# One output batch per half of a block, three halves of stacked keys, and scores in head pairs of both chunks

### What is the reference?

```python
q = (query @ w_q.T).reshape(B, T_q, N_HEADS, HEAD_DIM)          # query: layernorm(x), 256 x 512
k = (kv_source @ w_k.T).reshape(B, T_kv, N_HEADS, HEAD_DIM)     # kv_source: 25088 x 512
v = (kv_source @ w_v.T).reshape(B, T_kv, N_HEADS, HEAD_DIM)
attn = jax.nn.softmax(jnp.einsum('bqhd,bkhd->bhqk', q, k) * scale, axis=-1)
out = jnp.einsum('bhqk,bkhd->bqhd', attn, v).reshape(B, T_q, D_MODEL)
return out @ w_o.T
```

### What does the change do?

The attended values of both chunks of a half are issued in one batch of eight groups (32 matmuls), at step 1 of the body after that of its units, and added by one instruction. For that the probabilities have 20 slots of one unit in place of 6 of two. The stacked keys are kept for three halves in place of four, each in a buffer of its own; a half's keys are stacked in two parts of six transfers, each after the older half's units of those heads. Tiles and units take heads in the order of these parts: first two heads of either chunk, then the other two. In the last two bodies the units use four PSUM banks. After the last half the inverse sums are stored straight to their rows, ahead of two weight loads.

```diff
-SLOTS = 6
+SLOTS = 20
+KEPT = 3
...
-        probs = sb("probs", [P, SLOTS, 2, BK], F32)
+        probs = sb("probs", [P, SLOTS, BK], F32)
...
-        k_stack = [sb(f"k_stack{i}", [P, H, BK], F32R) for i in range(2)]
+        k_stack = [sb(f"k_stack{i}", [P, HP, BK], F32R) for i in range(KEPT)]
...
+        def unit_bank(h, s):
+
+            return (ps_proj if h > HALVES and s % 4 >= 2 else ps_unit)[:, s % 2, :]
...
+        def pair_of(s):
+
+            jp, a = s // 8, s % 8 // 4
+            return jp, a
+
+        def tile_head(s):
+            jp, a = pair_of(s)
+            return HG * a + 2 * jp + s % 4 // QT, s % QT
...
-                if r % 2 == 1 and in_range(h, 3, HALVES - 3):
-
-                    nxt = 2 * m + r // 2 + 1
-                    sync.wait_ge(v_projected, KT * (nxt - 1))
-                    sync.dma_start(ctx_raw[nxt % 2][:], ctx[nxt]).then_inc(ctx_landed[nxt % 2], 16)
...
-                    need(sync, unit_scored, STEPS * (h - 3))
-                    sync.wait_ge(k_hi_made, 2 * h + 2)
...
-                    for late in ((0, 1), (2, 3)) if h == 0 else (range(HG),):
+                    for late in range(2):
+                        need(sync, unit_scored, STEPS * (h - 3) + 8 * (late + 1) if h >= KEPT else 0)
+                        sync.wait_ge(k_hi_made, 2 * h + 2)
                         for row, part in ((0, k_hi), (1, k_hi), (2, k_lo)):
...
+                            for j in (2 * late, 2 * late + 1):
+                                sync.dma_start(
+                                    k_stack[h % KEPT][DH * row:DH * (row + 1), j:HP:HG, :].bitcast(F32),
+                                    part[DH * j:DH * (j + 1), :, :].bitcast(F32)
+                                ).then_inc(k_stacked[late][h % KEPT], 16)
...
+                if r % 2 == 0 and in_range(h, 2, HALVES - 4):
+
+                    nxt = h // 2 + 1
+                    sync.wait_ge(v_projected, KT * (nxt - 1))
+                    sync.dma_start(ctx_raw[nxt % 2][:], ctx[nxt]).then_inc(ctx_landed[nxt % 2], 16)
...
             halves(sync, half)
-            load_integers(1, up_q)
-
-
+
+            sync.wait_ge(sums_inverted, 1)
+            for b in range(4):
+                sync.dma_start(
+                    bass.AP(tensor=inverse_dram.tensor, offset=32 * b, ap=[[P, 2 * STEPS], [1, 32]]),
+                    stats_t[32 * b:32 * (b + 1), 0:32]).then_inc(inverse_stored, 16)
             sync.wait_ge(v_projected, 2 * HALVES)
             sync.dma_start(wo_sb[:], wo).then_inc(wo_landed, 16)
-
-            sync.wait_ge(sums_inverted, 1)
-            sync.dma_start(turned_dram[:, 0:32], stats_t[:, 0:32]).then_inc(turned_stored, 16)
...
             for chunk in range(C):
                 spread_row(inverse_dram, chunk, inverse_landed)
+            sync.wait_ge(unit_scored, STEPS * HALVES)
+            load_integers(1, up_q)
...
-                        if s % STEPS in (0, 2 * QT):
-
-                            pe.wait_ge(k_stacked[s // (2 * QT)][back], stacked_count(r, m, 1))
+                        if s % 8 == 0:
+
+                            pe.wait_ge(k_stacked[s // 8][(h - 1) % KEPT], stacked_count(h - 1))
...
-                    if s == 9 and in_range(h, 3, LAST):
-                        output(h - 3, 0)
-                    if s == 1 and in_range(h, 4, LAST):
-                        output(h - 4, 1)
-
-            def output(half_done, a):
+                    if s == (1 if h <= HALVES else 3) and in_range(h, 4, LAST):
+                        output(h - 4)
+
+            def output(half_done):
+
+                need(pe, out_added, 2 * half_done)
                 pe.wait_ge(v_made, KT * (half_done // 2 + 1))
-                pe.wait_ge(unit_exped, 2 * KT * (group + 1))
-                for kt in range(KT):
-                    for j in range(HG):
...
+                pe.wait_ge(unit_exped, STEPS * (half_done + 1))
+                for a in range(2):
+                    for kt in range(KT):
+                        for j in range(HG):
+                            head = HP * (half_done % 2) + HG * a + j
+                            last = nc.tensor.matmul(ps_out[DH * j:DH * (j + 1), 0, T * a:T * (a + 1)],
+                                                    v_sb[half_done // 2 % 2][:, kt, DH * head:DH * (head + 1)],
+                                                    probs[:, unit_slot(half_done, j // 2, a, kt),
+                                                          T * (j % 2):T * (j % 2 + 1)],
+                                                    start=(kt == 0), stop=(kt == KT - 1))
+                        last.then_inc(pair_used, 1)
```

More of the change, by code:

```diff
@@ L188, in perceiver_layer @@
         down_q = over("down_q", [P, C, I], BF16)
-        spot[0] = max(v_down_at + 4 * C * H * L, k_stack_at + 4 * H * BK)
-        gate_q = over("gate_q", [P, IT, D], BF16)
+        gate_q_at = k_stack_at + 4 * HP * BK * (HALVES % KEPT)
+        gate_q = over("gate_q", [P, IT, D], BF16, at=gate_q_at)
+        up_t = over("up_t", [P, C, I], BF16, at=gate_q_at)
+        assert 2 * IT * D <= 4 * HP * BK and HALVES % KEPT == KEPT - 1
+        spot[0] = v_down_at + 4 * C * H * L
         up_q = over("up_q", [P, IT, D], BF16)
+        down_t = over("down_t", [P, IT, D], BF16, at=spot[0] - 2 * IT * D)
         down_scale_row = over("down_scale_row", [P, D])
-        assert spot[0] <= nc.sbuf_usable_end
-        up_t = over("up_t", [P, C, I], BF16, at=spot[0] - 4 * D - 4 * IT * D)
-        down_t = over("down_t", [P, IT, D], BF16, at=spot[0] - 4 * D - 2 * IT * D)
+        assert spot[0] <= gate_q_at
         spot[0] = v_down_at
@@ L235, in perceiver_layer @@
         v_made = sem("v_made")
-        k_stacked = [[sem(f"k_stacked{i}_{late}") for i in range(4)]
+        k_stacked = [[sem(f"k_stacked{i}_{late}") for i in range(KEPT)]
                      for late in range(2)]
@@ L389, in in_range, with stacked_count, tile_column, unit_slot @@
             return not isinstance(h, int) or first <= h <= last
-        def stacked_count(r, m, back):
-            return 3 * HG // 2 * 16 * (m + (r - back) // 4 + 1)
+        def stacked_count(n):
+            return 3 * HG // 2 * 16 * (n // KEPT + 1)
+        def pair_of(s):
[4 more added lines that the diff above has]
+            return HG * a + 2 * jp + s % 4 // QT, s % QT
+        def tile_column(s):
+            head, t = tile_head(s)
+            return head * QT + t
+        def unit_slot(n, jp, a, kt):
+            return (STEPS * n + 8 * jp + 4 * a + kt) % SLOTS
         @block.sync
@@ L877, in half @@
                                                 ALU.subtract).then_inc(max_lo_made, 1)
[L878 to L879 removed]
+                    if s == 4 and in_range(h, 4, LAST):
+                        add_out(h - 4)
                     if s == 3 and in_range(h, 2, HALVES + 1):
@@ L1170, in half @@
                         tile = STEPS * (h - 1) + s
-                        back = (r - 1) % 4
-                        if s % STEPS in (0, 2 * QT):
-                            pe.wait_ge(k_stacked[s // (2 * QT)][back], stacked_count(r, m, 1))
+                        if s % 8 == 0:
+                            pe.wait_ge(k_stacked[s // 8][(h - 1) % KEPT], stacked_count(h - 1))
                             if isinstance(h, int) and h == 1:
-                                pe.wait_ge(q_stacked[s // (2 * QT)], 16 * 3 * HG // 2)
-                        head = HP * (back % 2) + s // QT
+                                pe.wait_ge(q_stacked[s // 8], 16 * 3 * HG // 2)
+                        head, t = tile_head(s)
                         need(pe, tile_summed, tile - 2)
-                        nc.tensor.matmul(tile_banks[tile % 3], q_stack[0:ROWS, head, P * (s % QT):P * (s % QT + 1)],
-                                         k_stack[back // 2][0:ROWS, head, :], start=True, stop=True
+                        nc.tensor.matmul(tile_banks[tile % 3],
+                                         q_stack[0:ROWS, HP * ((h - 1) % 2) + head, P * t:P * (t + 1)],
+                                         k_stack[(h - 1) % KEPT][0:ROWS, head, :], start=True, stop=True
                                          ).then_inc(tile_scored, 1)
@@ L1188, in half @@
                             if isinstance(h, int) and h == 3:
-                                pe.wait_ge(ones_landed, 32)
-                        need(pe, unit_exped, unit - 1)
-                        a, kt, jp = s // 8, s % 8 // 2, s % 2
-                        for j in range(2):
[L1193 to L1196, removed]
+                                pe.wait_ge(ones_landed, 16 * KEPT)
+                        if h <= HALVES:
+                            need(pe, unit_exped, unit - 1)
+                        elif h == HALVES + 1 and s < 2:
+                            pe.wait_ge(unit_exped, unit - 1)
+                        elif h == HALVES + 1 and s < 4:
+                            pe.wait_ge(v_made, 2 * HALVES)
+                        else:
```

(8 more changed lines are left out.)

83 lines of the change are left out of this document (33 added, 50 removed).

### Where does the old version spend its time?

How to read it: one execution, slowest core, us unless ns; L and a number is a source line. 1 busy time by engine, 2 the same in 40 slices (tenths; PEclk the granted TensorE clock), 3 DMA queues, 4 the chain that set the end, 5 groups by cost and what they waited for, 6 DMA issues and landing times.

```text
span 2473.6 us, 48368 instructions
## 1 busy us (share of the span) xinstructions
PE 2414.1 (98%) x16506; PEld 1844.4 (75%) x16506; DVE 1811.3 (73%) x3819; ACT 1952.6 (79%) x4952; POOL 399.1 (16%) x401
## 2 busy tenths in 40 slices
PE   7999999999999999999999999999999999999897
PEld 5777777777777777777777777777777777776664
DVE  5787787777777777777777777777777777776455
ACT  4788888888888888888888888888888888888233
POOL 1121121121121121111111211211211211210000
PEclk9999999999999999999999999999999999999998
DMA  6543543443443444444444444434434434433500
GB/s 174 131 105 97 131 108 99 125 111 101 121 116 98 118 116 104 111 116 108 112 112 114 110 108 120 111 101 129 108 99 125 109 99 124 108 93 91 225 5 9
DMA packets 180890, 272.13 MB, mean 110 GB/s; under 512 B 61156, under 2 KB 94436, under 8 KB 173220
## 3 DMA queue, kind: packets, MB, share of 16 engines
q1 hardware_dynamic: 175748, 264.58, 40.6%
q10 hardware_dynamic: 4896, 4.46, 0.6%
HBM read 104.84 MB, written 9.06 MB: 46 GB/s over the span
## 4 chain that ended last, share of the span: by engine, by line
PE 84%; DVE 5%; SPq 4%; DMA 3%; issue 2%; ACT 1%; POOL 0%; POOLq 0%; DVEq 0%; ACTq 0%
PE ps_proj L1108 20%; PE ps_proj L1140 18%; PE ps_out L1221 13%; PE ps_unit L1194 13%; PE ps_tile L1179 10%; PE ps_out L1179 5%; SPq L471 4%; DMA k_stack<-k_lo 2%; DVE block_neg_max L851 1%; DVE k_hi L811 1%; DVE ctx_hi L724 1%; PE ps_proj L1272 1%; PE ps_out L1321 1%; PE ps_tile L1272 1%; DMA ctx_raw<-in_ctx 1%
## 5 line engine op out<-in xcount | busy, mean ns | idle before, releaser
L642 ACT ACTIVATE probs<-ps_unit 128x512 f32<-128x512 f32 x1568 | 937.5, 599 | 326.0 <-PE ps_unit L1194 324.4
L851 DVE TENSOR_REDUCE block_neg_max<-ps_tile 128x1 f32<-128x512 f32 x1046 | 714.8, 685 | 361.0 <-PE ps_tile L1179 348.0
L651 ACT ACTIVATE ps_tile<-ps_tile,block_neg_max 128x512 f32<-128x512 f32 x1046 | 696.0, 665 | 38.4 <-DVE block_neg_max L851 33.1
L1194 PEld LDWEIGHTS ps_unit<-q_stack,k_stack 98*128 98x128 f32 x3136 | 593.6, 191 | 135.9 <-ACT probs L642 7.0
L1194 PE MATMUL ps_unit<-q_stack,k_stack 98*128 98x256 f32 x3136 | 635.2, 284 | 3.6 <-ACT probs L642 3.6
L851 DVE TENSOR_REDUCE block_neg_max<-ps_out 128x1 f32<-128x512 f32 x522 | 357.3, 685 | 176.3 <-PE ps_out L1179 170.0
L1179 PE MATMUL ps_tile<-k_stack,q_stack 96*128 96x512 f32 x1046 | 432.1, 413 | 12.3 <-DMA k_stack<-k_lo 9.7
L1221 PE MATMUL ps_out<-probs,v_sb 128*32 128x256 f32 x6272 | 381.2, 384 | 0.8 <-ACT probs L642 0.8
L577 POOL TENSOR_TENSOR o_acc<-o_acc,alpha_cols 128x256 f32<-128x256 f32 x196 | 139.9, 734 | 1374.0 <-DMA alpha_cols<-rows 1374.0
L651 ACT ACTIVATE ps_out<-ps_out,block_neg_max 128x512 f32<-128x512 f32 x522 | 347.2, 665 | 15.7 <-DVE block_neg_max L851 13.0
L560 POOL TENSOR_TENSOR ctx_lo<-ctx_raw,ctx_hi 128x512 fp32r<-128x512 f32 x196 | 253.2, 1293 | 520.7 <-DVE ctx_hi L724 506.7
(11 more groups left out here) (189 smaller groups left out, 2271.4 us busy)
## 6 DMA issues: line engine op xcount, KB each, us to landing
k_stack<-k_hi SPq DMA_DIRECT2D x784, 128.0 KB, 2.4
ctx_raw<-in_ctx SPq DMA_DIRECT2D x49, 1024.0 KB, 6.5
k_stack<-k_lo SPq DMA_DIRECT2D x392, 128.0 KB, 2.4
alpha_cols<-rows SPq DMA_DIRECT2D x196, 128.0 KB
weight_raw<-in_w_gate_up SPq DMA_DIRECT2D x22, 256.0 KB, 4.4
turned_stats<-stats_t SPq DMA_DIRECT2D x98, 48.0 KB, 1.5
q_stack<-turned_stats SPq DMA_DIRECT2D x196, 8.0 KB, 2.0
integer_weights<-weight_int ACTq DMA_DIRECT2D x22, 128.0 KB, 6.3
```

Source lines behind the costliest of these rows:

```text
L642: nc.scalar.activation(probs[:, pair % SLOTS, s % 2, :], ps_unit[:, s % 2, :], ACT.Exp).then_inc(unit_exped, 1)
L651: nc.scalar.activation(tile_banks[tile % 3], tile_banks[tile % 3], ACT.Exp, bias=block_neg_max[:, eta, s:s + 1], accum_out=block_sum[:, et ...
L851: nc.vector.tensor_reduce(block_neg_max[:, (r - 1) % 2, s:s + 1], tile_banks[tile % 3], AX.X, ALU.max, negate=True).then_inc(tile_maxed, 1)
L1194: last = nc.tensor.matmul(ps_unit[:, s % 2, T * j:T * (j + 1)], k_stack[back // 2][0:ROWS + 2, head, P * kt:P * (kt + 1)], q_stack[0:ROWS ...
```

### How long did it take before?

| what | value |
|---|---|
| time, median of 3 runs (lowest to highest) | 2477.83 us (2477.23 to 2480.61) |
| the profiled execution: its own time, its span | 2475.43 us, 2473.6 us |
| TensorE (PE) busy | 2414.1 us, 98% |
| ScalarE (ACT) busy | 1952.6 us, 79% |
| VectorE (DVE) busy | 1811.3 us, 73% |
| from 40 to 1240 us: PE busy, granted clock | 1191.33 us of 1200, 1.00 |
| PE waiting for stacked keys, in all | 13.0 us |
| a transfer of stacked keys (128 KB), issue to landing | 2.4 us |
| a context block (1024 KB), issue to landing | 6.5 us |

### What did the forecast say?

The prediction took TensorE to set the time of all 98 halves. From 2478 us it took 26 (batches) and 9 (end), added 2 (ScalarE) and took 2 (keys): 2443 us, 8 times in 10 between 2422 and 2464.

### Did it help?

Change in run time: -0.18%.

The kernel after takes 2474.37 us (median of 15 runs, 2470.81 to 2478.06) beside 2479.93 us for the kernel before on the same chips (15 runs, 2476.15 to 2482.89). The ratio is 0.9982, with a 95% interval of 0.9975 to 0.9989: faster by some 5.6 us, where 35 us were forecast. The profiled execution of the kernel after has a span of 2474.0 us, and that of the kernel before, 2473.6 us, was one of its faster ones, so the two traces are compared stage by stage and not by their sums.

A forecast was written before the change was run, and what follows sets the result against it.

The forecast's parts named there:

- The toll of a batch: Loop, around each output batch: entering, leaving, filling and draining saved once per half, 0.20 to 0.35 us, 26 us in all.
- only what leaves its stream counts there: All 98 halves: TensorE, busy 1191 of 1200 us, sets the time, so only work leaving its stream saves time.
- ScalarE's price, 2 us: Loop: a deeper backlog in the PSUM banks must bridge one batch of 3.8 us for ScalarE; 2 us charged.
- The end, 9 us: Behind the last half: a 9.12 us store and 2.65 us hop give way to one short store; 9 us gained.
- The keys, 2 us: Waits for stacked keys, 13 us, may shrink as only six transfers are needed first; 2 us gained.
- The way to the other side: Every half: late second key part and drained ScalarE stall TensorE 0.7 us, +69 us, giving 2512 us; slower given 0.11.

The follow-up runs named there:

- the version with the early cast: Kernel after, context block's transfer ahead of the second part of the keys, its four casts one VectorE instruction behind step 1's maximum: 2509.71 us.

### Why was the prediction wrong?

The prediction gave 2443 us (2422 to 2464), a gain of 35 us. The measured gain is 5.6 us, 2474.4 against 2479.9 us, and the main cause is a stall that the change itself made. The merged batch removes 32 us from TensorE's stream, and VectorE, which used the second batch to catch up, now makes TensorE wait 35 to 42 us more, most of it in every second body, where VectorE also casts a context block ("odd bodies" below; "stalls" are what the 94 full bodies of the loop take beyond the shortest of them, 10 to 17 us before and 52.6 us after). What is left over comes from the first three bodies, which are 7.5 us shorter, and from the end, which is 2.8 us shorter.

**The toll of a batch: right.** What a batch costs beyond its matmuls was put at 0.20 to 0.35 us per half, 26 us in all (20 to 34). The shortest body of the loop fell from 22.85 to 22.51 us, 0.34 us, which is 32 us in 94 bodies.
**The step that failed: "only what leaves its stream counts there".** The prediction took TensorE for the only limit of the loop and looked at ScalarE alone for the price of a longer batch. It did not look at VectorE, which is behind for part of every second body, and for which the batch at step 9 was a pause. In the trace of before VectorE's maximum starts 1.34 us behind its tile at step 9 and 0.54 us at step 10; after the change it is 1.5 to 1.7 us late from step 8 to step 12. With the context casts taken off VectorE the kernel took 2440.9 us, and the stalls fell to 18.4 us. That this is also what the prediction had forecast for the whole is chance, since other terms of it were wrong both ways. With the second batch put back alone it took 2472.8 us, 1.6 us below the kernel after: the toll came back and the stalls fell from 52.6 to 21.4 us.

**ScalarE's price, 2 us: right in that it is small.** ScalarE was to pay this for bridging the longer batch. With half of each unit's exponential left out the kernel took 2470.0 us, and the odd bodies stayed at 23.43 us. In the loop ScalarE only follows VectorE; the 4 us that this gained lie mostly behind it.

**Part of the stall is GpSimd's.** The change sends the scaling factors of the accumulator behind the second part of the keys and a context block, so they land at step 6 of the odd bodies, and GpSimd's scaling then runs beside VectorE's three small sums. They took 0.46, 0.16 and 0.60 us there, in place of 0.17 us each. With the scaling held back to step 14, behind the low parts of the context, the kernel took 2462.6 us, and the stalls were 39.1 us: 13.5 us are due to this overlap. Another 12.7 us belong to the steps at which the change puts VectorE's key copies and casts, since with the steps of before the kernel took 2464.1 us and the stalls were 39.9 us. These shares overlap and need not add up.

**The end, 9 us: wrong.** The chain of waits behind the last half ran through a store of 9.12 us and a hop of 2.65 us, and the prediction took most of that for gain, although it said itself that the last units and the last batch must also end. With the new end put alone into the kernel before, the time was 2481.7 us beside 2482.1 us. The division of the accumulator by the sums starts 35.0 us behind the last tile in place of 35.3: in the kernel before the last batch had ended only 1.5 us ahead of it. The 2.8 us by which the whole change shortens the end may come from its other parts there, such as the four banks for the units; none was tried alone. A chain shows what ended last, and not how close behind it the next one ends.

**The keys, 2 us: too small, and this term is the measured gain.** Only six transfers of stacked keys are needed first, and the prediction counted 2 us of shorter waits for that. The first three bodies fell from 59.5 to 52.0 us, about 2 us of which is a batch that they only hand on to the end. Sending the first heads' six transfers ahead of the other six is what does it: with the old order of transfers for the second and third half alone, those bodies took 60.5 us and the kernel 2481.3 us, no faster than the kernel before (ratio 1.0, 0.999 to 1.0009). Waiting for the second part earlier, with the new order of transfers, cost nothing (2472.8 us).

**The way to the other side** named late keys and a drained ScalarE, which would stall TensorE 0.7 us in every half. Neither was it: in the loop TensorE sat idle for stacked keys 9.2 us in all, against 4.4 and 9.6 us in two traces of the loop of before. The stall did come, with 0.38 to 0.45 us per half on average, but from VectorE.

One question stays open: even without the casts, one batch is worth 23 us and not 32 (2440.9 against 2463.9 us with two), since the stalls are 18.4 us with one and 10.4 with two. Three quarters of those 8 us lie in the odd bodies; what makes them was not tried.

### What carries over to other kernels?

Before taking work out of the stream of the busiest engine, read for each other engine, step by step, how far behind that stream it runs, and where it catches up: an interruption that costs the busy engine 0.34 us may be another's only pause. Move the other engine's burst into the new, longer pause first. With the casts put into the pause of the long batch and GpSimd's work moved away from VectorE's small sums, the same change gave 2445.9 us, 1.4% below the kernel before, in place of 0.2%. And a chain's longest link at the end is worth only its distance to the next chain, which has to be read as well.

### What did the hardware show?

An instruction of VectorE on 128x16 values, with both inputs in SBUF, takes 0.17 us alone and 1.07 to 1.33 us while GpSimd runs its own instructions of 1.25 us back to back beside it; a cast of 512 columns from SBUF to SBUF takes 0.41 us alone and 1.13 us beside GpSimd. Maxima over PSUM (0.68 us) and the low keys (one input in PSUM, 0.68 us) keep their times in the same stretch. The Trainium skill (SBUF — State Buffer, Who interferes with whom) says that the two engines share a pair of ports as an exclusive lock, that an instruction of VectorE with two SBUF inputs contends for it with one of GpSimd that reads SBUF, as does a copy or cast in a two-port mode, and that in such a mode whoever issues first holds the pair for its whole instruction. These traces agree: each small sum took about as long as one instruction of GpSimd, 1.25 us. What was new to me is the price in a kernel where neither engine is near its limit: with nothing but the order and start of GpSimd's work changed, the version with the early cast went from 2509.7 to 2445.9 us.
